# Attention stage: the order of each engine's instruction list set by a table of places

**Trace summary.** How to read it: one execution, slowest core, us unless ns; L and a number is a source line. 1 busy time by engine, 2 the same in 40 slices (tenths; PEclk the granted TensorE clock), 3 DMA queues, 4 the chain that set the end, 5 groups by cost and what they waited for, 6 DMA issues and landing times. The chain is left out here.

```text
span 934.9 us, 21688 instructions
## 1 busy us (share of the span) xinstructions
PE 778.9 (83%) x7349; PEld 672.2 (72%) x7350; DVE 659.2 (71%) x2217; ACT 583.5 (62%) x1250; POOL 630.1 (67%) x527
## 2 busy tenths in 40 slices
PE   3669878779736888898888888888887799999996
PEld 2658667667535777777677777767765699999996
DVE  4367998998736788878788887878886545555542
ACT  2036555556316877777877777787775656666662
POOL 1134655666549998989899898889981255666653
PEclk9589989899977999999999999999999799999998
DMA  8610111010053555455555544555540000000000
GB/s 275 199 33 18 43 46 37 31 25 24 13 161 126 184 158 177 151 157 163 156 179 158 176 151 153 168 152 183 154 132 2 1 23 22 22 22 22 22 20 26
DMA packets 90001, 92.75 MB, mean 99 GB/s; under 512 B 7532, under 2 KB 85268, under 8 KB 89780
## 3 DMA queue, kind: packets, MB, share of 16 engines
q1 hardware_dynamic: 87860, 87.36, 29.9%
q10 hardware_dynamic: 1728, 3.15, 1.1%
q0 software_dynamic: 320, 1.05, 0.3%
HBM read 87.32 MB, written 4.23 MB: 98 GB/s over the span
## 5 line engine op out<-in xcount | busy, mean ns | idle before, releaser
L1249 POOL TENSOR_TENSOR b_bias<-b_bias,b_mask_sum 128x1024 f32<-128x1024 f32 x128 | 300.1, 2385 | 0.0
L1167 DVE CUSTOM_DVE_ANT_0 b_prob<-ps,b_bias 128x256 f32<-128x256 f32 x512 | 190.3, 419 | 62.4 <-PE ps L985 54.0
L1078 ACT ACTIVATE b_prob<-b_prob,b_lowest 128x256 f32<-128x256 f32 x512 | 224.5, 505 | 8.9 <-DVE b_lowest L1167 8.9
L996 PE MATMUL ps<-ident,b_prob 128*128 128x128 f32 x1024 | 153.0, 277 | 46.3 <-ACT b_prob L1078 23.5
L996 PEld LDWEIGHTS ps<-ident,b_prob 128*128 128x128 f32 x1024 | 115.3, 141 | 65.9 <-ACT b_prob L1078 57.4
L1085 ACT ACTIVATE b_pT<-ps 128x512 f32<-128x512 f32 x128 | 76.6, 598 | 36.1 <-PE ps L996 36.1
L1175 DVE COPY b_pT<-ps 128x512 f32<-128x512 f32 x128 | 87.6, 684 | 3.5 <-PE ps L996 1.3
L1237 POOL TENSOR_SCALAR b_k_apart<-b_k,b_of_pair 128x512 fp32r<-128x512 f32 x64 | 43.1, 692 | 47.3 <-DVE b_k L1135 47.3
L379 PE MATMUL ps<-c_h_part,w_ff 128*128 128x256 f32 x256 | 73.9, 289 | 0.8 <-DVE c_h_part L1404 0.8
L381 PE MATMUL ps<-c_h_part,w_ff 128*128 128x256 f32 x256 | 73.1, 286 | 0.0
L380 PE MATMUL ps<-c_h_part,w_ff 128*128 128x256 f32 x256 | 73.1, 286 | 0.0
(11 more groups left out here) (200 smaller groups left out, 2113.5 us busy)
## 6 DMA issues: line engine op xcount, KB each, us to landing
b_bias<-in_fside_Bx16xSxS SPq DMA_DIRECT2D x64, 1024.0 KB, 5.5
x_lane<-in_x SPq DMA_DIRECT2D x16, 256.0 KB, 2.7
out<-c_rot SPq DMA_DIRECT2D x16, 256.0 KB, 2.1
a_ada<-ada_scratch ACTq DMA_DIRECT2D x12, 256.0 KB, 3.2
b_ff_raw<-in_ff SPq DMA_DIRECT2D x8, 256.0 KB, 5.4
rows<-in_rows SPq DMA_DIRECT2D x1, 1152.0 KB, 12.6
p_w<-in_L_cond_W SPq DMA_DIRECT2D x1, 1024.0 KB, 9.4
w_sr_w<-in_sr_w SPq DMA_DIRECT2D x2, 512.0 KB, 7.7
```

What stands on the lines that cost most here:

```text
L996: last = pe.transpose(ps[:, T_BANK + x % 2, j * P:(j + 1) * P], prob[:, x % NP_, j * P:(j + 1) * P], t["ident"][:, :])
L1078: act.activation(prob[:, r, j * S:(j + 1) * S], prob[:, r, j * S:(j + 1) * S], ACT.Exp, bias=lowest[:, r, j:j + 1], scale=-1.0).then_inc(e ...
L1167: dve.tensor_tensor_reduce(prob[:, r, j * S:(j + 1) * S], ps[:, S_BANK + e, j * S:(j + 1) * S], bias[:, y % BURSTS, 2 * e + j, :], -1.0, 3 ...
L1249: last = pool.tensor_tensor(part, part, mask_sum[l][:, y % TC:y % TC + 1, :] .to_broadcast([P, BU, S]), ALU.add)
```

**Old kernel.**

| | us |
|---|---|
| time, median of 3 runs | 939.41 (938.58 to 940.37) |
| the profiled execution's own time | 936.65 |
| its span in the profile | 934.9 |
| TensorE matmul busy | 778.9 (83%) |
| VectorE busy | 659.2 (71%) |
| ScalarE busy | 583.5 (62%) |
| GpSimd busy | 630.1 (67%) |

**Reference program.**

```python
x = _ln(src) * (1.0 + scale) + shift
q = (x @ Wq + bq).reshape(B, S, N_HEAD, HEAD_DIM).transpose(0, 2, 1, 3)   # k, v likewise
...
scores = jnp.einsum('bhqd,bhkd->bhqk', q / math.sqrt(HEAD_DIM), k)
scores = scores + attention_bias                       # (16, 16, 256, 256), float32
scores = jnp.where(src_mask, -jnp.inf, scores.astype(jnp.float32))
probs = jax.nn.softmax(scores, axis=-1).astype(v.dtype)
ctx = jnp.einsum('bhqk,bhkd->bhqd', probs, v)
ctx = ctx.transpose(0, 2, 1, 3).reshape(B, S, D)
x = x + (ctx @ Wo + bo)
h = _ln(x) * g2 + beta2
return x + _gelu2(h @ W1 + b1) @ W2 + b2
```

**Modification.** A slot is cut into eight ticks. A table gives each kind of piece its place in ticks: UNIT_AT for pieces of a unit (by its number in the burst), BURST_AT for those of a burst, BATCH_AT for those of a batch. Each engine's list is now made by walking the ticks and taking the pieces whose place has come; within a tick the order is that of the loops. Places of different engines are not compared with one another at run time. The pieces themselves, their semaphores and their buffers stay. On TensorE the list of a period of one burst becomes: scores of burst y+1, turns of units 2 and 3 of y, context product of y-1, turns of units 0 and 1 of y+1, turn back of y-1, scores of y+2; before it was scores of y+1, turn of unit 2, turn back of y-1, turn of unit 3 of y, turns of units 0 and 1 of y+1, context product of y, scores of y+2. GpSimd's work becomes a list of this kind too, with the first masked burst of a batch ahead of its keys; feed-forward weights are loaded after odd batches instead of even ones.

```diff
@@ -798,6 +798,23 @@
             run_stages(pool, stage)
 
 
+TICK = 8
+UNIT_AT = {
+    "bias": (-28, -30, -37, -39),
+    "exps": (-30, -32, -24, -28),
+    "turn": (-14, -17, -5, -13),
+    "copy": (-4, -7, -11, -8),
+}
+BURST_AT = {
+    "scores": -34, "apply": 43, "ctx_copy": 45, "ctx_back": 56, "sums": 69, "norm": 72, "mask": -75
+}
+BATCH_AT = {
+    "x_mm": -118, "x_hi": -131, "x_lo": -120, "q_mm": -113, "q_hi": -109, "q_lo": -98, "k_mm": -88,
+    "k_hi": -92, "k_lo": -83, "v_mm": -22, "v_in": -6, "keys": -45, "mask_bits": -81, "bo": -72,
+    "c_mm": 180, "c_hi": 180, "c_lo": 190, "o_mm": 195, "x4": 210, "ff": 100,
+}
+
+
 def attention(nc, a, t, ps):
 
     w, vecs, rows = t["w"], t["vecs"], t["rows"]
@@ -859,28 +876,28 @@
 
             return X_BANK if b else at_first
 
-        def in_units(x):
-            return 0 <= x < B * UNITS
-
-        def in_batches(b):
-            return 0 <= b < B
-
-        SLOTS = range(-BU, (B + 1) * UNITS)
-
-        def proj(k, when):
-
-            b = k // UNITS + 1
-            return b if k % UNITS == when and 1 <= b < B else None
-
-        def done(k, when):
-
-            b = k // UNITS - 1
-            return b if k % UNITS == when and in_batches(b) else None
-
-        def burst_after(k, slots):
-
-            y = (k - slots) // BU
-            return y if (k - slots) % BU == 0 and 0 <= y < B * BURSTS else None
+        def on_act(x):
+
+            return x % 2 == 0
+
+        def units(k, what):
+
+            for e in range(BU):
+                x, rest = divmod(k - UNIT_AT[what][e], TICK)
+                if rest == 0 and x % BU == e and 0 <= x < B * UNITS:
+                    yield x
+
+        def bursts(k, what):
+
+            y, rest = divmod(k - BURST_AT[what], TICK * BU)
+            return range(y, y + 1) if rest == 0 and 0 <= y < B * BURSTS else ()
+
+        def batches(k, what, first=0):
+
+            b, rest = divmod(k - BATCH_AT[what], TICK * UNITS)
+            return range(b, b + 1) if rest == 0 and first <= b < B else ()
+
+        TICKS = range(-2 * TICK * UNITS, TICK * UNITS * (B + 2))
 
         block = ctx.enter_context(nc.Block())
 
...
@@ -908,7 +925,7 @@
                 if b + 1 < B:
                     sp.wait_ge(q["mask"], b)
                     load_mask(b + 1)
-                if b % LANES == 0:
+                if b % LANES and b // LANES:
                     sp.wait_ge(ff_lo, b // LANES)
                     sp.dma_start(ff_raw[:, :], a["ff"][:, FP * (b // LANES):FP * (b // LANES + 1)]).then_inc(ff_in, 16)
 
...
@@ -1026,22 +1043,27 @@
             for what in (turn_x, queries, keys, values):
                 what(0)
             pe.wait_ge(once, ONCE)
-            for k in SLOTS:
-                if k % BU == 0 and in_units(k + BU):
-                    scores(k // BU + 1)
-                y = burst_after(k, BU + 1)
-                if y is not None:
+            for k in TICKS:
+                for x in units(k, "turn"):
+                    turn(x)
+                for y in bursts(k, "apply"):
+                    apply(y)
+                for y in bursts(k, "ctx_back"):
                     turn_back(y)
-                for when, what, which in ((0, turn_x, proj), (2, queries, proj), (4, keys, proj), (6, turn_ctx, done),
-                                          (8, output, done), (10, values, proj)):
-                    b = which(k, when)
-                    if b is not None:
-                        what(b)
-                if in_units(k + 2):
-                    turn(k + 2)
-                y = burst_after(k, BU - 1)
-                if y is not None:
-                    apply(y)
+                for y in bursts(k, "scores"):
+                    scores(y)
+                for b in batches(k, "c_mm"):
+                    turn_ctx(b)
+                for b in batches(k, "k_mm", first=1):
+                    keys(b)
+                for b in batches(k, "o_mm"):
+                    output(b)
+                for b in batches(k, "q_mm", first=1):
+                    queries(b)
+                for b in batches(k, "v_mm", first=1):
+                    values(b)
+                for b in batches(k, "x_mm", first=1):
+                    turn_x(b)
 
...
@@ -1094,18 +1116,22 @@
 
             for what in (x_high, q_high, k_high):
                 what(0)
-            for k in SLOTS:
-                if in_units(k + 1) and (k + 1) % 2 == 0:
-                    copy_turned(k + 1)
-                y = burst_after(k, BU)
-                if y is not None:
+            for k in TICKS:
+                for x in units(k, "copy"):
+                    if on_act(x):
+                        copy_turned(x)
+                for x in units(k, "exps"):
+                    exps(x)
+                for b in batches(k, "c_hi"):
+                    ctx_high(b)
+                for y in bursts(k, "ctx_copy"):
                     copy_ctx(y)
-                if in_units(k + 3):
-                    exps(k + 3)
-                for when, what, which in ((0, x_high, proj), (2, q_high, proj), (4, k_high, proj), (6, ctx_high, done)):
-                    b = which(k, when)
-                    if b is not None:
-                        what(b)
+                for b in batches(k, "k_hi", first=1):
+                    k_high(b)
+                for b in batches(k, "q_hi", first=1):
+                    q_high(b)
+                for b in batches(k, "x_hi", first=1):
+                    x_high(b)
 
         @block.vector
...
@@ -1197,24 +1223,28 @@
             dve.tensor_reduce(of_pair[:, :], head_rows[:, :].rearrange("p (a j) -> p j a", j=2), AX.X, ALU.add).then_inc(once, 1)
             for what in (x_low, q_low, k_low, v_whole):
                 what(0)
-            for k in SLOTS:
-                y = burst_after(k, BU + 2)
-                if y is not None:
+            for k in TICKS:
+                for x in units(k, "copy"):
+                    if not on_act(x):
+                        copy_turned(x)
+                for x in units(k, "bias"):
+                    add_bias(x)
+                for b in batches(k, "c_lo"):
+                    ctx_low(b)
+                for b in batches(k, "k_lo", first=1):
+                    k_low(b)
+                for y in bursts(k, "norm"):
                     norm(y)
-                if in_units(k + 4) and k % BU:
-                    add_bias(k + 4)
-                for when, what, which in ((1, x_low, proj), (3, q_low, proj), (5, k_low, proj), (7, ctx_low, done),
-                                          (9, residual, done), (11, v_whole, proj)):
-                    b = which(k, when)
-                    if b is not None:
-                        what(b)
-                if in_units(k + 1) and (k + 1) % 2 == 1:
-                    copy_turned(k + 1)
-                if in_units(k + 4) and k % BU == 0:
-                    add_bias(k + 4)
-                y = burst_after(k, BU + 1)
-                if y is not None:
+                for b in batches(k, "q_lo", first=1):
+                    q_low(b)
+                for b in batches(k, "x4"):
+                    residual(b)
+                for y in bursts(k, "sums"):
                     sums(y)
+                for b in batches(k, "v_in", first=1):
+                    v_whole(b)
+                for b in batches(k, "x_lo", first=1):
+                    x_low(b)
 
         @block.gpsimd
...
-            for b in range(B):
+            def mask_bits(b):
                 l = b % LANES
-
                 pool.wait_ge(mask_in[l], 16 * (b // LANES + 1))
                 pool.tensor_scalar(mask_sum[l][:, :, :], mask8[l][:, :, :], MASKED, 0.0, ALU.mult, ALU.add).then_inc(q["mask"], 1)
 
+            def keys_apart(b):
+                l = b % LANES
                 pool.wait_ge(q["k_lo"], b + 1)
                 if b >= LANES:
                     pool.wait_ge(score_mm, UNITS * (b - 1))
@@ -1238,26 +1269,40 @@
                                                   0.0, ALU.mult, ALU.add)
                     last.then_inc(k_ready, 1)
 
+            def residual_bias(b):
                 pool.wait_ge(q["x_mm"], b + 1)
                 pool.tensor_tensor(t["x3"][:, b, :, :], t["x3"][:, b, :, :],
                                    rows[:, ROWS["bo"]:ROWS["bo"] + 1, :].to_broadcast([P, TC, D]), ALU.add).then_inc(q["x3b"], 1)
+
+            def mask_bias(y):
+                b, _m, c = burst_of(y)
...
+                pool.tensor_tensor(t["ff"][:, 1, eighth], ff_raw[:, :], t["ff"][:, 0, eighth].bitcast(F32),
+                                   ALU.subtract).then_inc(ff_lo, 1)
+
+            for k in TICKS:
+                for b in batches(k, "bo"):
+                    residual_bias(b)
+                for b in batches(k, "ff"):
+                    if b % LANES == LANES - 1:
+                        split_ff(b // LANES)
+                for b in batches(k, "keys"):
+                    keys_apart(b)
+                for y in bursts(k, "mask"):
```

(17 more changed lines are left out.)

**Effect.** The edit saved 4.6% of the run time.

| | before | after |
|---|---|---|
| median, us | 939.89 (938.58 to 941.62, 4 runs) | 896.63 (895.5 to 897.2, 4 runs) |
| ratio, 95% interval | | 0.9537 (0.9518 to 0.9556) |
| span of the profiled execution, us | 934.9 | 893.8 |
| TensorE matmul, VectorE, ScalarE, GpSimd busy, us | 778.9, 659.2, 583.5, 630.1 | 785.0, 658.4, 580.7, 631.1 |

Busy times hardly moved: the same work with fewer holes. In the kernel after, L1002 are the scores, L1013 the turns, L1030 the context product, L1040 the turn back, L1193 the bias pass, L1268 the keys, L1283 the mask.

A forecast was written before the change was run, and what follows sets the result against it. The prediction took a ring of waits through TensorE's in-order list to bound attention, with no engine full. Moving the context product would save 64 x 0.4 = 26 us: 939.4 - 26 = about 914 us, range 898 to 936.

The forecast's parts named there:

- a ring through TensorE's list: Attention bursts, about 6.8 us each: TensorE's in-order list waits on VectorE and ScalarE and delays the next scores; no engine full.
- The move of the context product: TensorE's list in attention: product placed between old and new turns, scores start sooner, 0.4 us a burst, 64 bursts, 26 us.
- a bound of 0.7 us: Next scores on TensorE: at best they start 1.08 - 0.38 = 0.7 us sooner; 64 bursts would give 45 us.
- The cap: GpSimd in attention: its work needs 24.4 us a batch, so at most 2.7 us saved a batch, 43 us in all.
- The sum: Whole kernel: 939.4 - 26 = about 914 us, all of the saving on the path, range 898 to 936.
- GpSimd's wait for the keys: GpSimd waits 25.7 us for keys' low halves in nine batches; first mask burst ahead fills part; no separate gain given.
- The other way: ScalarE and VectorE deliver copies or exponentials late: 0.3 us more a burst, 19 us, 958 us; chance of slower 0.13.

**Why the prediction had the cause right and the size too small.**

The main cause of the 43.3 us (939.9 to 896.6) is the place of the context product's chain, above all that of the product in TensorE's list. With that chain alone moved (the product behind the last turn of the next burst, its copy, turn back and division along with it) the kernel took 911.8 us, 28.4 us less. That the product's place does most of this, and not that of its copy on ScalarE, is argued from the waits; the two were not moved apart. The rest came from the other lists until GpSimd was full: a batch went from 27.1 to 24.5 us, and GpSimd is busy for 59.6 of 60 us.

- **What bounds it: a ring through TensorE's list, not a full engine.** Right. In the ring the turns wait for ScalarE's exponentials, these for VectorE's bias pass, that for the scores, and the scores stand in TensorE's list behind turns and context product. Before, TensorE waited 0.83 us in the burst looked at for the exponential ahead of the first turn of the next burst, while the context product (1.08 us) held back scores whose inputs were there. With half of GpSimd's mask work left out, the kernel before still took 936.5 us and VectorE's wait for scores stayed at 30.0 us in 240: GpSimd was not what held it. The Trainium skill, page "Perfetto Trace Analysis", section "Engine Utilization", puts as the mark of a well-optimized kernel that at least one engine comes close to full utilization. The trace agrees: before, the fullest was GpSimd at 54.0 of 60 us, and after the gain it is at 59.6.
- **The move of the context product: 0.4 us a burst, 26 us.** Right in size: moved alone it gave 28.4 us, 28.4 / 64 = 0.44 us a burst. The 0.4 was "a little over half" of a bound of 0.7 us, a share that no row gave, so the close hit is in part luck. VectorE's wait for scores fell from 30.0 to 7.9 us in 240 us.
- **The cap: GpSimd needs 24.4 us a batch, so 43 us at most.** Right, and it is where the kernel came to rest: 24.5 us a batch, 43.3 us. With half of the mask work left out the kernel after fell to 876.6 us, 20.0 us further, so GpSimd's work and not TensorE's list now sets the time. The cap itself says 939.4 - 43 = 896.4 us, yet the range stopped at 898, short of it; the kernel took 896.6.
- **The sum: one term of 26 us, so 914 us, and 898 at the lowest.** Wrong, and this is the step that failed. It held the context product alone and put the gain of all other moves at nothing, without a reason; the other lists appeared only as a risk. They gave 43.3 - 28.4 = 14.9 us. With the batch pieces (projections, high and low parts, output) put back to their old places the new kernel took 906.0 us, so these places are worth 9.4 us: waits ahead of matmuls were 13.4 us in 240 with the old places and 5.8 with the new. With GpSimd's old list put back it took 899.6 us, 2.9 us more than with the new one. What is left, 43.3 - 28.4 - 9.4 - 2.9 = 2.6 us, goes to the order of units by difference only: that order was not run alone, under a cap the shares need not add up, and the kernel before itself came out at 939.9 to 940.5 us from one round to the next.
- **GpSimd's wait for the keys (25.7 us in nine batches), which its new list fills in part.** The prediction gave this no price, and little was there. The wait was as large as the gain, 2.9 against 2.6 us a batch, but it was slack. GpSimd's new list alone gave 2.4 us (937.8). With only the context chain moved and GpSimd's list untouched the wait fell from 25.7 to 10.3 us: it was the rest of the ring that made GpSimd wait.
- **The other way: copies and exponentials come later than TensorE's new order wants them, 958 us.** It did not happen: in the kernel after no wait is left ahead of the turns' matmuls (0.0 us against 20.1 in 240).

**What to carry to other kernels.**

Where no engine is full and every engine has a fixed list, look for a piece that stands ahead of ready work on one side and a wait for another engine on the other side, and exchange them; price that, but then ask what the fullest engine allows, since a reordering of all lists can go all the way there. An idle time on the fullest engine shows whether it binds only when its work is cut: the same cut was worth 4.1 us before the change and 20.0 us after. The next step here is to take mask work off GpSimd.

**What the runs showed of the hardware.**

TensorE's matmul busy time grew without more work, and so hid how much room was left. Before, TensorE was busy for 51.48 / 60 x 27.1 = 23.3 us a batch by one stretch of the profile, and after for 58.08 / 60 x 24.5 = 23.7 us, which left it looking 97% full. In the batch from 428.5 to 453 us it was busy for 24.23 of 24.5 us at the full granted clock. Yet with half of GpSimd's mask work left out, a whole batch took 23.2 us. The Trainium skill, page "Trainium Kernel Development and Optimization", section "Best Practices", says to judge the distance to the roofline by MFU (the share of the peak matmul rate that a kernel reaches) and by how busy LDWEIGHTS is, not by matmul busy time. No run here decides whether weight loads measure better: a batch became 5.6% faster from the kernel after to the one with half of the mask work (24.5 to 23.2 us), matmul busy time rose by 3.3% (58.08 to 60.00 of 60 us) and that of weight loads by 3.9% (48.05 to 49.94).

The clock fell behind two of the five waits of TensorE for GpSimd in 380 to 620 us. TensorE stood for 1.71 us ahead of the scores at 502.02; two microseconds later its granted clock was 0.50, the lower of its two levels (1.2 GHz), and from 508 on 1.00 again (busy us of PE, PEld, DVE, ACT, POOL, then clock, DMA):

```profile
504.00:506.00 2.00, 2.00 (x11) 2.00 (x11) 0.88 (x5) 0.35 (x1) 2.00 (x2) 0.50 0.82 253
```

The same came behind the wait of 1.81 us at 404.04 (0.50 from 406 to 408), but not behind that of 1.79 us at 599.96 (1.00 from 600 to 608). At the lower clock a projection matmul took 0.41 us instead of 0.28. GpSimd was busy for 24.33 of the 24.5 us of that batch all the same, so the kernel's pace stayed GpSimd's.

GpSimd's mask addition, 1024 float32 elements a partition with two inputs, took 2.39 us in the kernel after and 2.385 us before. The Trainium skill, page "GPSIMD Engine Reference", section "Elementwise — side-by-side cycle accounting", has 4497 ns for 2048 float32 elements of a two-input addition. Half of that, 2.25 us as an estimate, is about 6% below the trace.
